# The last group of a recommendation tower, worked in two tiles of 128 samples instead of one group of 256

**Trace summary.** The page is one execution under the profiler, slowest core; times in us unless marked ns, Lnnn a source line. Parts: engine busy times, 40 slices in busy tenths (PEclk is TensorE's granted clock), DMA queues, the critical chain, the costliest instruction groups (busy, mean ns, idle before and its releaser), DMA issues.

```text
span 371.2 us, 10309 instructions
## 1 busy us (share of the span) xinstructions
PE 327.5 (88%) x4194; PEld 312.3 (84%) x4194; DVE 262.9 (71%) x745; ACT 147.2 (40%) x246; POOL 248.0 (67%) x260
## 2 busy tenths in 40 slices
PE   0776599999999999999999999999999999999265
PEld 0675589997999899997999899997999799998164
DVE  4889998958688667956796867956796868832012
ACT  2355553424515352535424352525343451536003
POOL 5877577777777777777777777777777777750000
PEclk9989999999999999999999999999999999999759
DMA  6999676472463436453556336443648236210400
GB/s 168 247 318 298 163 121 174 127 126 74 106 156 92 128 80 169 117 128 81 122 148 108 100 72 165 117 126 80 159 125 124 72 81 169 76 45 4 102 20 0
DMA packets 41559, 45.36 MB, mean 122 GB/s; under 512 B 21664, under 2 KB 34600, under 8 KB 41512
## 3 DMA queue, kind: packets, MB, share of 16 engines
q1 hardware_dynamic: 28021, 22.92, 26.2%
q0 software_dynamic: 8192, 16.79, 17.2%
q10 hardware_dynamic: 5299, 4.98, 4.7%
HBM read 38.47 MB, written 6.20 MB: 120 GB/s over the span
## 4 chain that ended last, share of the span: by engine, by line
PE 63%; DVE 18%; ACT 7%; DMA 6%; issue 4%; SPq 1%; ACTq 1%; DVEq 0%
PE bank_E L412 29%; PE bank_G L449 14%; DVE onehot L691 9%; PE bank_H L472 7%; PE bank_T L431 4%; DMA shared<-in_tbl 3%; PE bank_H L463 3%; ACT h1T_hi L626 2%; PE bank_H L431 2%; DVE table_lo L764 2%; PE bank_H L478 2%; ACT shared L621 2%; ACT ET L576 2%; DVE shared L733 2%; DMA squares<-shared 1%
## 5 line engine op out<-in xcount | busy, mean ns | idle before, releaser
L394 POOL DMA_INDIRECT E<-in_tbl,idx x256 | 247.8, 968 | 82.8 <-issue 77.2
L691 DVE TENSOR_SCALAR onehot<-rows,vid 128x256 fp32r<-128x256 int32 x640 | 200.7, 387 | 20.3 <-PE bank_E L412 15.9
L412 PE MATMUL bank_E<-onehot,table_hi 128*128 128x256 f32 x640 | 161.0, 290 | 20.8 <-DVE table_lo L764 20.8
L412 PE MATMUL bank_E<-onehot,table_lo 128*128 128x256 f32 x640 | 157.9, 286 | 0.0
L412 PEld LDWEIGHTS bank_E<-onehot,table_hi 128*128 128x128 f32 x640 | 124.4, 194 | 23.0 <-DVE table_lo L764 22.3
L412 PEld LDWEIGHTS bank_E<-onehot,table_lo 128*128 128x128 f32 x640 | 124.6, 195 | 0.0
L576 ACT ACTIVATE ET<-bank_E 128x512 f32<-128x512 f32 x40 | 32.7, 818 | 100.2 <-PE bank_E L412 97.2
L449 PEld LDWEIGHTS bank_G<-ET 128*54 128x54 f32 x2048 | 53.7, 130 | 5.7 <-issue 3.7
L449 PE MATMUL bank_G<-ET 128*54 128x54 f32 x2048 | 56.6, 214 | 1.9 <-DVE ET L698 1.6
L589 ACT ACTIVATE shared<-bank_G 119x432 f32<-119x432 f32 x64 | 34.0, 532 | 33.5 <-PE bank_G L449 31.6
L727 DVE TENSOR_TENSOR h1T_lo<-shared,h1T_hi 128x512 fp32r<-128x512 f32 x16 | 11.1, 697 | 37.9 <-ACT h1T_hi L626 37.9
(11 more groups left out here) (61 smaller groups left out, 284.1 us busy)
## 6 DMA issues: line engine op xcount, KB each, us to landing
rows<-in_rows SPq DMA_DIRECT2D x80, 128.0 KB, 4.5
shared<-in_tbl SPq DMA_DIRECT2D x10, 512.0 KB, 7.7
E<-in_tbl,idx POOLq DMA_INDIRECT x256, 2.6
squares<-shared ACTq DMA_DIRECT2D x16, 189.0 KB
squares<-shared SPq DMA_DIRECT2D x16, 189.0 KB
zT<-squares SPq DMA_DIRECT2D x62, 26.0 KB
dense<-in_dense SPq DMA_DIRECT2D x8, 128.0 KB
E<-in_w1p ACTq DMA_DIRECT2D x1, 768.0 KB, 7.3
```

The costliest lines, as they stand in the source:

```text
L394: pool.indirect_dma_start(out=E[:, tile % ETILES, table, :], out_offset=None, in_=gathered_tables[table], in_offset=bass.IndirectOffsetOnA ...
L412: last = nc.tensor.matmul(bank[bank_of(("PICK", g, unit))][:, half * GROUP:(half + 1) * GROUP], part[:, k, c * D:(c + 1) * D], onehot[:, n ...
L691: last = nc.vector.tensor_scalar(onehot[:, n % RING, c, :], rows_sb[n % ROWRING][:, :], vid[:, c:c + 1], None, op0=ALU.is_equal)
```

**Starting point.**

| what | value |
|---|---|
| median of three runs | 373.58 us (373.11 to 373.7) |
| the profiled execution, its own time | 373.0 us |
| its span | 371.2 us |
| PE busy | 327.5 us, 88% |
| DVE busy | 262.9 us, 71% |
| ACT busy | 147.2 us, 40% |
| POOL busy | 248.0 us, 67% |
| mean granted TensorE clock | 0.977 of full |

**Computes.**

```python
e = stack([tbl_f[ids[:, f]] for f in range(26)], axis=1)       # 2048 x 26 x 128
sd = einsum('bfd,bd->bf', e, dense)
pairs = einsum('bfd,bgd->bfg', e, e)[:, iu, ju]                 # 325 pairs, f < g
h = concatenate([dense, sd, pairs, dense], axis=1)
h = maximum(h @ W_top1 + b_top1, 0)                             # 607 x 512
h = maximum(h @ W_top2 + b_top2, 0)                             # 512 x 256
y = h @ W_top3                                                  # 256 x 1
```

**Patch.** In the last group alone, the copies of the Gram banks go to `GL`, which keeps the two tiles apart, and each tile has its own scratch, signals and banks. Tile 0's squares are written after Gram unit 3 by SP, which also issues all sixteen of tile 0's reads and half of tile 1's; ScalarE writes tile 1's squares and issues the other half of its reads. VectorE makes the high part of tile 0's `zT`, ScalarE that of tile 1. Layer 1 (dense part and pairs) and layer 2 run on TensorE for tile 0, then for tile 1, with 128 moving columns for each matmul instead of 256, and twice as many matmuls. Layer 3 stays in one bank, with two matmuls for each tile. The other groups are as before. Cut to its core:

```diff
+LAST = NGROUP - 1
+LAST_BANKS = {"L1": (E0, E1, H0, H1B), "L2": (T0, T1, G0, G1), "L3": (E0,)}
...
+        GL = shared[0:ROWS, 0:GCOLS].rearrange("q (t c p) -> q t c p", t=TILES, p=NQ)
...
+        def tile_columns(x, t):
+            return x.rearrange("d c (j t q) -> d c j t q", j=NJ, t=TILES)[:, :, :, t, :]
+        def last_l1_out(t, m):
+            return bank[bank_of(("L1", LAST, 2 * t + m // 2))][:, (m % 2) * P:(m % 2 + 1) * P]
+        def write_last_squares(eng, t):
+            wait_copied(eng, "G", LAST, range(t * GUNITS // TILES, (t + 1) * GUNITS // TILES))
...
+            for j in range(NJ):
+                h, k = divmod(j, PAIR)
+                r0 = TILE_COLS * h + SLOTS * k
+                eng.dma_start(last_squares[t, j, :, :, :], GL[r0:r0 + SQROWS, t, SLOTS * k:SLOTS * (k + 1), :]
+                              ).then_inc(half_written[t], 16)
+        def read_last_pairs(eng, t, reads):
+            eng.wait_ge(half_written[t], 16 * WRITES)
...
+            for c, row, cell, n in reads:
+                eng.dma_start(zT[row:row + n, c, :].rearrange("m (j t q) -> m j t q", j=NJ, t=TILES)[:, :, t, :],
+                              cells[cell:cell + (SLOTS + 1) * (n - 1) + 1:SLOTS + 1, :, :]
+                              ).then_inc(half_loaded[t], 16)
...
# SP
-                write_squares(sync, g, (0, 1))
-                read_pairs(sync, g, sync_reads(g))
+                if g < LAST:
+                    write_squares(sync, g, (0, 1))
+                    read_pairs(sync, g, sync_reads(g))
...
+            write_last_squares(sync, 0)
+            read_last_pairs(sync, 0, READS)
+            read_last_pairs(sync, 1, READS[1::2])
...
# TensorE
+            def last_layer1(t):
+                pe.wait_ge(half_z_hi_ready[t], 1)
+                for m in range(M1):
+                    for c, n in enumerate(CHUNK):
+                        for w in (w1p_hi, w1p_lo):
+                            nc.tensor.matmul(last_l1_out(t, m), w[0:n, c, m * P:(m + 1) * P],
+                                             tile_columns(zT_hi[0:n, :, :], t)[:, c, :, :], start=False, stop=False)
+                pe.wait_ge(half_z_lo_ready, t + 1)
...
+            def last_layer2(t):
+                cols = slice(t * P, (t + 1) * P)
...
+                                nc.tensor.matmul(bank[bank_of(("L2", LAST, 2 * t + u))][:, 0:P],
+                                                 w[:, c, u * P:(u + 1) * P], h1T_hi[:, c, cols],
+                                                 start=(c == 0 and w is w2_hi), stop=False)
...
+            for layer in (last_layer1_dense, last_layer1, last_layer2):
+                for t in range(TILES):
+                    layer(t)
+            last_layer3()
...
# ScalarE
+                write_last_squares(act, 1)
+                read_last_pairs(act, 1, READS[0::2])
+                act.wait_ge(half_loaded[1], 16 * len(READS))
+                nc.scalar.activation(tile_columns(zT_hi[:, :, :], 1), tile_columns(zT[:, :, :], 1), ACT.Copy
+                                     ).then_inc(half_z_hi_ready[1], 1)
+                for t in range(TILES):
+                    hidden1(t)
...
# VectorE
+                dve.wait_ge(half_loaded[0], 16 * len(READS))
+                nc.vector.tensor_copy(tile_columns(zT_hi[:, :, :], 0), tile_columns(zT[:, :, :], 0)
+                                      ).then_inc(half_z_hi_ready[0], 1)
```

**Forecast.** Bound: the last group's unhidden chain from Gram copies to output. From 352.9, layer 1 takes 6.6 and 4.1 us, layer 2 5.5, to 369.1 (367.57 before); 0.5 us comes back, about +1 us: 374.5 us, range 366.5 to 377.

**Outcome.** New time over old: 1.0309, so slower.

The changed kernel takes 384.81 us (median of 4 runs, 383.55 to 386.79), the kernel before 373.35 us in the same comparison: ratio 1.0309, 95% interval 1.0276 to 1.0342. It is slower by some 11.5 us.

What follows compares the result with a forecast made beforehand.

Steps and rivals of the forecast that it cites:

- Tile 0's squares leave 5 us earlier: Last group: squares leave at Gram unit 3's copy, 339.33 not 344.42; layer 1 of tile 0 starts near 352.9, not 355.62.
- the landing of tile 0's four writes: Last group: four half-size writes of tile 0's squares on SP were estimated to land near 344.3.
- Tile 1's pairs: Last group: SP reads tile 1's eight after tile 0's sixteen, so they land near 355.5, after the 354.70 of before.
- A 128-column matmul saves nothing: Layers 1 and 2, last group: a 128-column matmul takes 0.115 us, or 0.21 at half clock, as with 256 columns.
- The clock comes back after 26 matmuls at half clock: Layer 1 of tile 0: 26 matmuls at 0.21 us, then 10 at 0.115, 6.6 us in all; later ones at 0.115.
- The h1 copies hide under the other tile: Between layers 1 and 2: copies on the path from 363.02 to 365.86 before would now hide under the other tile.
- The rival: Layers 1 and 2: 128-column matmuls cost half, layer 2 ends near 361.5, about 367 us; no own chance, faster 0.38 overall.
- The other rival: Layers 1 and 2: a 128-column matmul dearer than the 256-column one gives 380 us or more; no own chance given.
- the 1 us forecast: End of the kernel: moves by about +1 us, with layer 3 and the copies halved giving back 0.5 us; slower 0.44.

**Why the prediction was wrong.**

The forecast was 374.5 us, in a range from 366.5 to 377; the changed kernel took 384.81 us, against 373.35 us before. The main cause of the 11.5 us: after the wait for the pairs, TensorE's clock stood at 1.2 GHz, and the layers in matmuls of 128 columns never brought it back to 2.4 GHz. All 120 matmuls of layers 1 and 2 went at some 0.21 us, 25.9 us in all. With the same matmuls streaming their 128 columns twice, the clock came back some 6 us after layer 1 started and the kernel took 373.24 us instead of 384.81; with the clock kept up by useless matmuls in the wait, the same 120 matmuls took 13.6 us.

Measured from the end of the copy of Gram unit 3, in us, worked out from the chains of waits and the spans:

| kernel | layer 1 starts | layer 1 ends | layer 2 ends | span ends |
|---|---|---|---|---|
| before | 16.3 | 22.8 | 28.2 | 31.9 |
| changed | 11.7 | 27.4 | 37.6 | 41.4 |
| changed, columns streamed twice | 11.8 | 23.3 | 28.8 | 31.6 |
| changed, the wait filled | 13.5 | 21.7 | 27.1 | 30.0 |
| changed, half the weights | 11.7 | 18.1 | 21.0 | 23.9 |

The row of the kernel before that ends its layer 2 (start us, us, what):

```profile
367.33 0.24 PE bank_G L500 x2
```

Between the two profiled executions the span grew by 10.9 us (371.2 to 382.1). Of these, 1.4 us lie ahead of the copy, whose end lies between 338.37 and 340.93 us in the seven traces, and 9.5 us behind it. Layer 1 starts 4.6 us earlier; layers 1 and 2 take 25.9 us instead of 11.9 us with the h1 copies; what follows takes 0.1 us more. With the columns streamed twice, layers 1 and 2 take 17.0 us. So the clock's not coming back accounts for 8.9 us, and twice as many matmuls at the old pace, less the hidden copies, for 5.1 us, about what the earlier start gives.

Step by step:

- *Tile 0's squares leave 5 us earlier and layer 1 of tile 0 starts near 352.9 instead of 355.62.* Right in kind, too small: the start moved from 16.3 to 11.7 us after the copy. The term that was mis-sized is the landing of tile 0's four writes, put at 344.3, 5.0 us after the copy, and measured 3.4 us after it (340.73 to 344.10). The chain runs through this start, so it did count: it hid part of the loss. Tile 1's pairs were put later than before and came in 14.2 us after the copy, against 15.4 us for all pairs before; that could not show in the time, since PE was the chain from layer 1 on.
- *A 128-column matmul saves nothing; the pace is that of the 256-column one.* Right: 0.11 us at full clock and 0.213 us at half. It was taken from the 128-column transposes of the kernel before, seven loads in 0.80 us, and carried over. The cause is the weight load: with 64 columns streamed the pace stayed at 0.21 us, with 64 weight columns loaded it fell to 0.114 us at half clock. The Trainium skill ("TensorE: Matmul & The Clock Gate", section "LDWEIGHTS (loading the stationary operand)") puts a load at its columns divided by 1.2, in ns, whatever the rows; for 128 columns that is an estimate of 107 ns, and the trace agrees at full clock, 0.11 us. At half clock the runs show twice that, 0.213 us, and the measurement decides.
- *The clock comes back after 26 matmuls at half clock, and everything behind them goes at 0.115 us.* This is the step that failed. It took the return of the clock from the kernel before, where it came some 6 us after layer 1 started, as if that were a matter of time alone. There each matmul streamed 256 columns; with 128 columns behind the same load the clock stayed at 0.50 to the end. Layer 1 of tile 0 took 7.9 us where 6.6 were forecast, that of tile 1 7.7 us instead of 4.1, layer 2 10.2 us instead of 5.5. With the columns streamed twice the three took 7.2, 4.3 and 5.5 us, and the kernel 373.24 us, 1.3 us under the forecast.
- *The h1 copies hide under the other tile.* Right: no ScalarE or VectorE row stands in the chain between 352.46 and 380.13.
- *The rival: matmuls of 128 columns cost half, and the time is about 367 us.* It did not come: halving the streamed columns left the pace, and only halving the loaded weights lowered it. Its sum was short as well, since 48 matmuls at half of 0.115 us are 2.8 us and not the 2.3 us put for layer 2. The other rival, a matmul dearer than that of 256 columns at 380 us or more, was near in time but for another reason: at the same clock the price was the same.

That the kernel came out slower, as was held likeliest, is luck in part: the 1 us forecast came from the count of matmuls, and with the clock back there is no loss. But bringing it back by doubled columns does not make the change pay: that kernel is level with the one before (ratio 1.0011), as the earlier start and the hidden copies are spent on twice as many matmuls at an unchanged pace. With the wait filled instead the ratio was 0.9867 (interval 0.9769 to 0.9964), but its runs spread from 368.43 to 382.36 us.

Left open is what exactly the clock responds to. The runs show that it rose with 256 columns behind a load of 128, and with 128 behind a load of 64, and not with 128 or 64 behind a load of 128. Whether a stream of 128 columns keeps a full clock is not settled either: it did for 13.6 us in the trace with the wait filled, while in the trace with 64 columns streamed the clock fell during the dense part of layer 1, some 2 us after TensorE had stood idle for 1.29 us.

**What to carry to other kernels.**

Splitting a stage to overlap it splits the moving side of its matmuls but not their weight loads: read the pace from start to start of rows with the new size before counting on a saving, and take it as unchanged where the load is as long as the old stream. Where a stage starts at half clock after a wait, do not carry over the moment at which the clock came back in the old shape; the same loads with half the columns behind them may not bring it back, as here through some 27 us. To see whether the clock costs, stream the same columns twice: if that is faster, it does.

**What the runs showed of the hardware that was not expected.**

- A TensorE with no gap in its rows can stay at 1.2 GHz: some 27 us in the changed kernel with 128-column fp32r matmuls behind 128-column loads.
- The granted clock can fall in the middle of such a stream: from 1.00 to 0.50 between 346.0 and 346.5 us in the dense part of layer 1, 128 columns a matmul, of the run that streamed 64 columns behind it, with PE busy in all of that stretch, though idle for 1.29 us some 2 us earlier.
- At half clock, 128x128 fp32r loads follow each other every 0.213 us, whether 64, 128 or 256 columns stream behind them.
